# One change to a fused attention and expert-FFN kernel: sixteen tiles from the first schedule instead of eight, and experts' weights signalled one by one

**Profiler page.** How to read it: one execution, slowest core, us unless ns; L and a number is a source line. 1 busy time by engine, 2 the same in 40 slices (tenths; PEclk the granted TensorE clock), 3 DMA queues, 4 the chain that set the end, 5 groups by cost and what they waited for, 6 DMA issues and landing times.

```text
span 702.1 us, 10838 instructions
## 1 busy us (share of the span) xinstructions
PE 628.4 (90%) x2958; PEld 348.4 (50%) x2959; DVE 392.7 (56%) x1187; ACT 287.9 (41%) x744; POOL 309.9 (44%) x272
## 2 busy tenths in 40 slices
PE   4599999999999999999989985069969999999995
PEld 2344455454555444555445542037536666666663
DVE  3676888888978879877799761033412222222221
ACT  1556756555555555555455531013312222222221
POOL 2344655555545884646755453003711222222231
PEclk9899999999999999999999999569989999999998
DMA  7805776756665766575756678981342222222222
GB/s 273 296 1 125 168 168 140 175 141 160 156 154 138 197 160 167 140 182 126 202 125 154 168 180 236 358 310 16 99 98 46 46 45 45 45 45 45 46 30 24
DMA packets 92648, 95.32 MB, mean 136 GB/s; under 512 B 11056, under 2 KB 86704, under 8 KB 92592
## 3 DMA queue, kind: packets, MB, share of 16 engines
q1 hardware_dynamic: 70448, 72.07, 37.7%
q10 hardware_dynamic: 15360, 13.64, 8.0%
q0 software_dynamic: 6784, 8.95, 7.9%
HBM read 27.72 MB, written 12.36 MB: 57 GB/s over the span
## 4 chain that ended last, share of the span: by engine, by line
PE 66%; issue 9%; SPq 7%; DMA 6%; POOL 6%; DVE 4%; ACT 2%; ACTq 0%; POOLq 0%; DVEq 0%
PE ps_s L1194 13%; PE ps_s L1374 12%; PE ps_o L1219 12%; PE ps_a L1127 7%; PE ps_o L1402 7%; PE ps_a L1229 6%; SPq L269 3%; POOL probs L505 3%; POOL x_regrouped L493 2%; DMA out_dram<-yg,ids 2%; PE ps_o L1205 2%; PE ps_s L1121 2%; DVE blocksT L974 2%; PE ps_t L1395 2%; DMA w_sb<-W3T_dram 2%
## 5 line engine op out<-in xcount | busy, mean ns | idle before, releaser
L505 POOL TENSOR_TENSOR probs<-probs,inv_sum 128x802 f32<-128x802 f32 x128 | 195.0, 1525 | 158.2 <-DVE inv_sum L953 157.4
L616 ACT ACTIVATE probs<-probs,neg_max 128x401 f32<-128x401 f32 x256 | 159.3, 624 | 151.2 <-DVE neg_max L962 146.5
L962 DVE CUSTOM_DVE_ANT_0 probs<-ps_s,biases 128x401 f32<-128x401 f32 x256 | 136.8, 572 | 52.9 <-PE ps_s L1194 51.0
L1374 PE MATMUL ps_s<-w_sb,xgT 128*128 x296 | 143.2, 608 | 25.8 <-SPq L392 24.0
L544 POOL DMA_INDIRECT out_dram<-yg,ids x36 | 56.3, 1564 | 196.2 <-DVE yg L1086 192.2
L974 DVE STREAM_TRANSPOSE blocksT<-probs 128x832 f32<-128x832 f32 x128 | 133.2, 1041 | 9.1 <-POOL probs L505 9.1
L1219 PE MATMUL ps_o<-probsT,v_sb 128*64 128x512 f32 x512 | 124.9, 611 | 5.7 <-DMA probsT<-blocksT 5.7
L1194 PE MATMUL ps_s<-kT,qT 64*128 64x201 f32 (+1 forms) x1024 | 122.6, 359 | 2.2 <-issue 1.4
L1194 PEld LDWEIGHTS ps_s<-kT,qT 64*128 64x128 f32 x1024 | 83.4, 188 | 79.8 <-DVE neg_max L962 43.1
L1074 DVE TENSOR_TENSOR gated<-ps_s,silu 128x512 f32<-128x512 f32 x37 | 25.6, 691 | 150.4 <-PE ps_s L1374 137.8
L1374 PEld LDWEIGHTS ps_s<-w_sb,xgT 128*128 128x128 f32 x296 | 54.4, 196 | 66.4 <-issue 64.7
(11 more groups left out here) (142 smaller groups left out, 421.1 us busy)
## 6 DMA issues: line engine op xcount, KB each, us to landing
probsT<-blocksT SPq DMA_DIRECT2D x288, 96.0 KB
probsT<-blocksT SPq DMA_DIRECT2D x96, 128.0 KB
probsT<-blocksT ACTq DMA_DIRECT2D x96, 96.0 KB
xg<-x_regrouped SPq DMA_DIRECT2D x39, 129.0 KB, 2.0
probsT<-blocksT ACTq DMA_DIRECT2D x32, 128.0 KB
w_sb<-W1T_dram SPq DMA_DIRECT2D x8, 512.0 KB, 10.3
w_sb<-W2T_dram SPq DMA_DIRECT2D x8, 512.0 KB, 10.2
w_sb<-W3T_dram SPq DMA_DIRECT2D x8, 512.0 KB, 10.5
```

What stands on the lines that cost most here:

```text
L505: pool.tensor_tensor(duo, duo, inv_sum[:, u:u + 2].unsqueeze(2).to_broadcast([P, 2, LASTK]), ALU.mult)\
L616: act.activation(probs[:, b, 0:LASTK], probs[:, b, 0:LASTK], ACT.Exp, bias=neg_max[:, b:b + 1], scale=-1.0, accum_out=sum_exp[:, b:b + 1]) ...
L962: dve.tensor_tensor_reduce(probs[:, b, 0:LASTK], ps_s[u % 4][:, 0:LASTK], biases[:, tile, :], HD ** -0.5, 3e38, ALU.add, ALU.min, neg_max[ ...
L1374: mm = pe.matmul(bank[:, :], xgT[:, buf, k, :], w_sb[:, bass.ds(expert, 1), (n * KT + k) * FH:(n * KT + k + 1) * FH].squeeze(1), start=(k ...
```

**Starting point.**

| what | value |
|---|---|
| time, median of 3 runs | 698.39 us (696.87 to 698.49) |
| time of the profiled execution | 703.82 us |
| its span | 702.1 us |
| mean granted clock of PE | 0.962 of full speed |
| PE busy | 628.4 us (90%) |
| DVE, ACT, POOL busy | 392.7, 287.9, 309.9 us |
| DMA | 95.32 MB, mean 136 GB/s |
| expert tiles run | 36 |

**Reference program.**

```python
def _L0_ffn_ref(x, Wg, W1, W2, W3):
    gate_out = jnp.einsum('bsd,ed->bse', x, Wg)
    top_v, top_i = jax.lax.top_k(gate_out, 2)
    probs = jax.nn.softmax(top_v, axis=-1)
    out = jnp.zeros_like(x)
    for e in range(8):
        w_e = jnp.sum(probs * (top_i == e), axis=-1)
        h1 = jnp.einsum('bsd,hd->bsh', x, W1[e])
        h2 = jnp.einsum('bsd,hd->bsh', x, W2[e])
        g = h1 * jax.nn.sigmoid(h1) * h2
        y = jnp.einsum('bsh,dh->bsd', g, W3[e])
        out = out + y * w_e[..., None]
    return out
x = x + jnp.tanh(g_xattn[0]) * _L0_xattn_ref(_layernorm(x), ctx, mask, Wq, Wk, Wv, Wo)
x = x + jnp.tanh(g_ffn[0]) * _L0_ffn_ref(_layernorm(x), Wg, W1, W2, W3)
```

**Change tried.** Five things are changed together. (1) The first schedule waits for three routed groups and names 16 tiles; it is computed at steps 133 to 137 of the attention's 140 instead of 106 to 110, and all of the 24 scatters must have landed before the first tile's load (before: 16). (2) Group 3's routing stages are spread over tiles 0 to 9, and the second schedule's operations over tiles 7 and 8. (3) Expert 0 is loaded after the regroup transfers of chunk 29 and expert 1 after those of chunk 31, instead of after all of them and after the tiles' loads; SP signals each expert once the next two have been issued, instead of all after the last issue. (4) SP loads tiles 8 to 13 before it writes the pad rows, and tiles 14 and 15 behind them. (5) ACT issues 8 of the 16 regroup transfers of the last chunk instead of 4.

```diff
@@ -52,7 +52,7 @@
 W_COL, ID_COL, XW = D, D + 1, D + 2
 RSQRT_BITS = float(0x5f3759df)
 RING = 8
-N1 = RING
+N1 = 2 * RING
 EW = 3 * KT * FH
 CN = GT + 1
 MASK_DMAS = 4
@@ -60,8 +60,10 @@
 
 ROUTE0 = HP * GT + 15
 LAST_STAGE = 25
-BESIDE = ((0, 1, 2, 3, 4, 5, 6, 7), (8, 9, 10), (12, 13, 14, 15, 16), (17, 18, 19, 20, 21, 22, 23), (24, 25), (), (), ())
-SCHED_STEP = 106
+
+BESIDE = ((0, 1, 2, 3), (4, 5, 6, 7), (8, 9, 10), (12, 13, 14), (15, 16), (17, 18, 19, 20, 21), (22,), (23,), (24,), (25,))
+SCHED_TILES = {7: range(0, 10), 8: range(10, 21)}
+SCHED_STEP = 133
 LAST_WO = DUOS + 10
 STEPS_FAST = DUOS + 12
 
@@ -254,6 +256,9 @@
 
         block = ctx.enter_context(nc.Block())
 
+        def beside(n):
+            return BESIDE[n] if n < len(BESIDE) else ()
+
         def first(n, count):
             return isinstance(n, int) and n < count
 
@@ -336,6 +341,10 @@
                 sp.dma_start(out[g * GQ:(g + 1) * GQ, :].rearrange("(t p) d -> p t d", p=P),
                              xs[:, GT * g:GT * g + GT, :]).then_inc(stored[g], 16)
 
+            def expert_there(e):
+                sp.wait_ge(expert_in[e], 48)
+                sp.nop().then_inc(experts_ready, 1)
+
             def load_tile(i, k):
                 s = RING * i + k
                 if not first(s, RING):
@@ -350,25 +359,34 @@
                     if c >= 2:
                         sp.wait_ge(pv_ready, c - 1)
                     for g in range(4):
-                        for b in range(3):
+                        for b in range(2 if c == CHUNKS - 1 else 3):
                             regroup(sp, c, g, b)
                     if c in (13, 21, 29):
                         store(c // 8 - 1)
-
-                sp.wait_ge(masked_ready, 2 * DUOS)
-                load_expert(sp, 0)
+                    if c == CHUNKS - 3:
+
+                        sp.wait_ge(q_ready, CHUNKS)
+                        load_expert(sp, 0)
+                load_expert(sp, 1)
+                expert_there(0)
                 for slot in range(2):
                     sp.wait_ge(probsT_in[slot], 16 * REGROUP * CHUNKS // 2)
                 sp.wait_ge(sched_ready, 2)
-                sp.wait_ge(scattered, 16 * 2 * GT * 2)
-                for k in range(N1):
+                sp.wait_ge(scattered, 16 * 2 * GT * (NR - 1))
+                for k in range(RING):
                     load_tile(0, k)
-                for e in range(1, 4):
-                    load_expert(sp, e)
+
+                sp.wait_ge(masked_ready, 2 * DUOS)
+                load_expert(sp, 2)
+                load_expert(sp, 3)
+                expert_there(1)
 
                 sp.wait_ge(pv_ready, CHUNKS)
                 for e in range(4, NE):
                     load_expert(sp, e)
+                    expert_there(e - 2)
+                expert_there(NE - 2)
+                expert_there(NE - 1)
             with sp.Else():
                 settled(sp)
                 sp.dma_start(g_wk[:, :, :], Wk.rearrange("(k p) n -> p k n", p=P)).then_inc(g_w_in, 16)
@@ -382,23 +400,25 @@
                     store(g)
                 for e in range(NE):
                     load_expert(sp, e)
+                    expert_there(e)
                 sp.wait_ge(sched_ready, 2)
                 sp.wait_ge(scattered, 16 * 2 * GT * (NR - 1))
-                for k in range(N1):
+                for k in range(RING):
                     load_tile(0, k)
 
-            for e in range(NE):
-                sp.wait_ge(expert_in[e], 48)
-                sp.nop().then_inc(experts_ready, 1)
+            for k in range(RING - 2):
+                load_tile(1, k)
             sp.wait_ge(pads_made, 2)
             sp.dma_start(out[S:, :], pads[:, 0:D]).then_inc(stored[NR], 16)
             store(NR - 1)
             sp.dma_start(x_regrouped[NOWHERE:, :], pads[:, :]).then_inc(padded, 16)
             write_pads(sp, 0, NE)
+            for k in range(RING - 2, RING):
+                load_tile(1, k)
             sp.wait_ge(padded, 16 * (NE + 1))
             sp.wait_ge(scattered, 16 * 2 * NT)
             sp.wait_ge(sched_ready, 4)
-            with sp.Fori(1, FULL // RING) as i:
+            with sp.Fori(N1 // RING, FULL // RING) as i:
                 for k in range(RING):
                     load_tile(i, k)
             for s in range(FULL, NG):
@@ -546,13 +566,13 @@
 
             for n in range(NR - 1):
                 pool.wait_ge(stored[n], 16)
-            for k in range(N1):
-                for s in BESIDE[k]:
+            for n in range(N1):
+                for s in beside(n):
                     routing(NR - 1, s)
-                add_tile(0, k)
+                add_tile(n // RING, n % RING)
             for n in (NR - 1, NR):
                 pool.wait_ge(stored[n], 16)
-            with pool.Fori(1, FULL // RING) as i:
+            with pool.Fori(N1 // RING, FULL // RING) as i:
                 for k in range(RING):
                     add_tile(i, k)
             there = tiles_there(pool)
@@ -655,7 +675,9 @@
                         if c >= 2:
                             act.wait_ge(pv_ready, c - 1)
                         for g in (0, 1) if n % 4 == 2 else (2, 3):
-                            regroup(act, c, g, 3)
+
+                            for b in (2, 3) if c == CHUNKS - 1 else (3,):
+                                regroup(act, c, g, b)
                 act.wait_ge(probs_ready, 2 * DUOS)
                 act.wait_ge(oT_ready, CHUNKS)
 
@@ -734,11 +756,11 @@
             copy_xgT(0, 0)
             silu_of(0)
             copy_xgT(1, 1)
-            for k in range(N1):
-                for s in BESIDE[k]:
+            for n in range(N1):
+                for s in beside(n):
                     routing(NR - 1, s)
-                ffn_tile(0, k)
-            with act.Fori(1, FULL // RING) as i:
+                ffn_tile(n // RING, n % RING)
+            with act.Fori(N1 // RING, FULL // RING) as i:
                 for k in range(RING):
                     ffn_tile(i, k)
             there = tiles_there(act)
@@ -1008,7 +1030,7 @@
                         routing(r, s)
                     if SCHED_STEP <= n < SCHED_STEP + 5:
                         if n == SCHED_STEP:
-                            dve.wait_ge(routed, 2)
+                            dve.wait_ge(routed, NR - 1)
                         schedule(False, range(5 * (n - SCHED_STEP), min(5 * (n - SCHED_STEP) + 5, SCHED_OPS)))
 
             with dve.If(last_block_only(dve)):
@@ -1094,14 +1116,14 @@
 
             dve.sem_inc(y_ready, 1)
             gate(0)
-            for k in range(N1):
-                for s in BESIDE[k]:
+            for n in range(N1):
+                for s in beside(n):
                     routing(NR - 1, s)
-                if k == 4:
+                if n in SCHED_TILES:
                     dve.wait_ge(routed, NR)
-                    schedule(True, range(SCHED_OPS))
-                ffn_tile(0, k)
-            with dve.Fori(1, FULL // RING) as i:
+                    schedule(True, SCHED_TILES[n])
+                ffn_tile(n // RING, n % RING)
+            with dve.Fori(N1 // RING, FULL // RING) as i:
                 for k in range(RING):
                     ffn_tile(i, k)
             there = tiles_there(dve)
@@ -1424,13 +1446,13 @@
                     transpose_x(i, k + 2)
                 project_down(s, now)
 
-            for k in range(N1):
-                for s in BESIDE[k]:
+            for n in range(N1):
+                for s in beside(n):
                     routing(NR - 1, s)
-                if k == N1 - 1:
+                if n == N1 - 1:
                     pe.wait_ge(sched_ready, 4)
-                ffn_tile(0, k)
-            with pe.Fori(1, FULL // RING) as i:
+                ffn_tile(n // RING, n % RING)
+            with pe.Fori(N1 // RING, FULL // RING) as i:
                 for k in range(RING):
                     ffn_tile(i, k)
             there = tiles_there(pe)
```

**Effect.** Run time went down by 5.0%.

The changed kernel takes 662.3 us (median of 4 runs, 661.78 to 665.69) against 698.44 us for the kernel before in the same session: 36.1 us less, ratio 0.9497, 95% interval 0.9462 to 0.9532. That lies inside the forecast range and 2.1 us under the forecast 664.4.

What follows compares the result with a forecast made beforehand. PE was taken as bound by what SP brings and signals. Minus 23, 3 and 9 made minus 35, less a delay of one or two: 698.4 less 34 is 664.4 us, between 656 and 675.

Steps and rivals of the forecast that it cites:

- minus 23: Tile 0's first products: signalling expert 0 before any tile is loaded starts them at 438 instead of 461.24 us, minus 23.
- minus 3 for the clock: Tile 0's first eight matmuls: most of the long pause that left them at half the clock goes, minus 3 us.
- the pause before tile 8: Tile 1 to tile 8: late second schedule, pad writes and reload cost 11 us; sixteen tiles remove it, counted minus 9.
- one us given back for adds beside the weights' traffic: Adds sharing the DMA engines with weights: a delay of one or two us, taking minus 35 to minus 34.
- no change at the end of attention: End of attention: expert 0's 1.5 MB precede two chunks' regroup transfers, but the last chunk has two issuing queues; unchanged.
- The 2 us that I set aside for the spread second schedule: Between tiles 1 and 8: 2 us allowed for the spread schedule, out of the 11, leaving minus 9.
- The scatters as tile 0's bound: Tile 0's start: third group's scatter bounds it; tiles' loads 3 us later than before, tile 0's products at 438 us.
- The way to a slower kernel: Sixteen tiles: chained adds stretch from 5.8 to over 8 us, giving back 37 us, about 701 us; slower 0.02.

**Why the forecast was right, and where its sum was not.**

The forecast was 664.4 us, with minus 23 for the signal of the experts, minus 3 for the clock, minus 9 for the pause before tile 8, one us given back for adds beside the weights' traffic, and no change at the end of attention; the kernel measured 662.3 us in one session and 666.5 in another, against 698.4 before.

**The main cause is the signal.** In the kernel before, SP waits for the eight experts' weights only after it has issued all of their 24 transfers, and PE, with tile 0 transposed at 436 us, waits 23.7 to 24.0 us for expert 0. With the signals one by one and nothing else changed, the kernel took 676.1 us, 22.3 less than before; with everything changed but the signals left at the end it took 687.9, and PE's wait was 20.76 us. The step "minus 23" was right: from attention's end to tile 0's first product the traces have 25.0 us before and 1.05 after. The stretch from step 127 of attention (chunk 29's product with V) to tile 0's first product fell by less, 22.05 us, because the end of attention itself took 1.9 us longer.

**The clock: right.** Tile 0's eight matmuls took 6.65 us behind the long wait, with a granted clock of 0.56 of full speed over the wait, and 0.56 over the matmuls themselves, which is near the lower of PE's two levels (1.2 of 2.4 GHz). Without the wait they took 3.69 us at a granted clock of 1.00; tile 0 to tile 1 fell by 3.03 us. With only 3.60 us of idle time ahead of the tile, in the kernel with eight tiles, the first schedule moved and expert 0 signalled ahead of the tiles' loads, they took 6.45 us again, at 0.57.

**The pause before tile 8: right in its mechanism, a little too large.** In the kernel before, PE waits 5.3 to 5.7 us ahead of tile 8 for rows that SP can load only behind the second schedule and the pads. I counted 11 us and gave back 2; the trace I read it from had 2.75 us of a delay that a second trace of the same kernel lacks. Tile 1 to tile 8 was 52.47 us there and is 44.62 now, minus 7.85. My sum of seven steady tiles (40.7) and 3.6 of routing matmuls on PE gives 44.3, so the stretch is now bound by PE alone. The 2 us that I set aside for the spread second schedule do not exist: with the routing put back beside tiles 0 to 4 and the second schedule in one piece at tile 4, the stretch was again 44.62 us and the ratio 0.9522 beside 0.9519. So sixteen tiles from the first schedule, with SP's order of loads that goes with them, do it, and the spreading nothing that shows. In all five traces of kernels with sixteen tiles the stretch is 44.6 us, in the three with eight tiles and single signals 52.9 to 53.8.

**"The end of attention I leave unchanged" was the step that failed, twice, with opposite signs.** First, I saw the schedule move from step 106 to step 133 and gave it no price. At step 106 DVE paces the scores (busy 13.2 of 14 us there), and the schedule's 23 operations, 0.10 to 0.43 us each and 4.1 in all, sit between them: PE waited 0.79 and 3.19 us and, in one of two traces, then ran partly at the lower clock (granted 0.62). With the move made in the kernel of eight tiles with single signals, step 127 started 4.2 us earlier (402.05 against 406.23). From attention's first product with V to step 127 the kernel before took 336.35 and 335.16 us in two traces and the changed kernel 332.27 in both of its own, so the move gives back 2.9 to 4.1 us there. At step 133 the same operations stand in time in which DVE waits for PE.

Second, expert 0's 1.5 MB go ahead of the last two chunks' regroup transfers in SP's queue. Chunk 30's product with V waits 2.13 us for them, which it does not with expert 0 loaded late. From step 127 to attention's end four traces with the early load have 29.7 to 34.0 us, and six without it 26.8 to 29.5: the kernel before, its variants, and the changed kernel with expert 0 late, which differs by this alone and has 29.2. So the early load costs there, by these traces 0.6 us and more, by a size that varies from one execution to the next. (The Trainium skill, "DMA: Bandwidth & Descriptors", section "Queues, rings and completion order", says that on each DMA engine descriptors are consumed in the order of their ring. These rows agree.) In a second trace of the changed kernel chunk 31's wait was 4.88 us and tile 0 began 5.2 us later, which is the whole difference of the spans, 665.2 and 660.0: 3.1 of it are the later start of that product and 1.4 its lower clock. Why the wait is 2.2 us in one and 4.9 in the other was not settled. Nor were expert 1's earlier load and ACT's larger share of the last chunk's transfers tried by themselves.

**The scatters as tile 0's bound: right, as one of two chains.** I put the tiles' loads 3 us later than before; they start at 429.97 instead of 427.30. In the changed kernel PE is through with attention within 0.3 us of tile 0's rows. Loading expert 0 late gained nothing (665.6 us, ratio 0.9544 with an interval that overlaps): in its trace chunk 31's product started 2.0 us earlier (422.24 against 424.22) but took 5.35 us instead of 3.65, at a granted clock of 0.68, and then PE waited 1.36 us for the rows. I had put tile 0's first product at 438; it was at 433.4 in one trace and 438.6 in the other. Both had the earlier step 127 (402.6 and 402.8), and the second lost it again at chunk 31.

**The sum.** From the kernel before: signals one by one, 698.4 to 676.1; the schedule moved, with expert 0 signalled ahead of the tiles' loads, to 673.3; sixteen tiles with the routing unspread, the earlier loads of experts 0 and 1 and ACT's larger share of the last chunk's transfers, to 664.6; the spreading, no difference (666.5 in that session). The middle step is small, and its interval overlaps with that of the signals alone. The move alone brought nothing (677.2): PE reached step 127 4.2 us earlier, but the tiles' loads wait for the third group's scatters and started 1.5 us later, the signal came behind their 8.6 us of issue, and after that wait tile 0's matmuls took 6.35 us instead of 3.69. With that signal first the kernel took 3.9 us less.

That the forecast came within 2.1 us is partly luck. By the traces, the terms I had are worth minus 22.05, minus 3.03 and minus 7.85, 32.9 us where I had 34. The 2.9 us that attention gave back by the schedule's move stood at nothing in my sum and made up for it. In the second session the kernel took 4.2 us more; in the trace from there the excess lies at the end of attention, where I had also put nothing.

**The way to a slower kernel did not happen.** I had feared that each add, waiting for the one before, would pace sixteen tiles beside the weights' traffic. POOL did wait up to 6.6 us for an add to land, 17.2 us in four waits; PE lost 1.4 us in all between 433 and 545 us, none of it to an add, so the one us that I had given back for them did not come either.

**What to carry to other kernels.**

A semaphore that stands for "all of it" makes the first user wait for the last transfer's issue; where transfers are issued for 20 us or more, signal each piece, and put the signal ahead of the next lot of issues, since a signal waits behind issues just as a transfer does. Small operations on an engine that paces a stage can cost about their length there (23 of them, 4.1 us long, cost 2.9 to 4.1); moved to a stage where that engine waits, they cost nothing that these traces show, but the gain counts only if no other chain ends at the same point. Before two kernels' traces are laid beside each other, take the second trace of one of them: here 2.75 us of a term were a delay of a single execution, and 1.86 us of a difference a later start.

**What the runs showed of the hardware.**

- Issuing the loads of eight tiles of 129 KB took SP 8.4 to 9.3 us, and a signal behind them came only after their end: PE had transposed tile 0 at 431.8 us and began its products at 437.1.
- The eight scatters' last instruction ended at 424.0 us, and SP, which waited for the landing of all of them, issued the next load at 429.97 us, 6 us later; expert 1's weights had been issued at 415 to 417 us, and the DMA engines were busy 0.77 of the stretch from 424 to 430.
- Matmuls that take 3.65 us for sixteen at the full clock took 5.0 to 5.7 us behind waits of 2.1 to 5.4 us for the regroup transfers, but not always: in one and the same trace they took 5.35 us (mean granted clock 0.68) behind a wait of 2.13 and 3.65 us (1.00) behind one of 2.24.
- In two traces of one and the same kernel a wait of 3.19 us at the same step was followed by 2.89 + 1.69 us of matmuls (mean granted clock 0.62) in one and by 1.99 + 0.95 (1.00) in the other.
